# The last group in two halves, the normalised product HN on VectorE, and another order of the steps

### What is the reference?

```python
def ln(x): return (x - mean(x)) / sqrt(var(x) + 1e-5)
h = relu(ln(x)); A = adj + I; s = A.sum(-1) ** -0.5
x = x + (s * A * s.T) @ (h @ W) + b                       # layer 0
h = relu(ln(x))                                           # layer 1
c = bn2(conv17(relu(bn1(h.T @ conv1))))                   # 17 taps along the nodes
xc = relu(c + h.T).T
q = h @ w_se.T + b_se; P = exp(-dist2(q, q)) * mask       # mask = adj
m = P @ relu(h @ w_msg.T + b_msg)
x = x + gru(concat(xc, m), h)                             # gates r, z, tanh
h = relu(ln(x))                                           # layer 2
att = softmax(h @ h.T / sqrt(128)) * adj; att = att / (att.sum(2) + 1e-10)
ctx = upper(att) @ (h @ Wl.T + bl) + diag(att) * (h @ Ws.T + bs) + lower(att) @ (h @ Wr.T + br)
x = x + relu(ln_w * ln(ctx) + ln_b)
h = relu(ln(x)); n = (adj.sum(-1) + 1e-6) ** -0.5         # layer 3
f = (adj @ ((h @ theta) * n)) * n
g = sigmoid(h @ W_t + b_t)
x = x + elu(g * f + (1 - g) * (h @ W_h))
```

### Which lines change?

From its gates on, group 31 is worked as two halves of two graphs, each with its own semaphore counts and its own PSUM banks (`LAST`, `LAST_CTX`). HN, the normalised tile times the degree factor, was four scaled activations on ScalarE with a scale and a bias from GpSimd; it becomes one product of XH3 and the factor on VectorE, as it already was for the last group. The lists of all engines get another order in head, step and tail. (In the step, the lists of TensorE, GpSimd, ScalarE and VectorE are also cut at another place, so that lines moved from the start to the end, or back, with a letter changed only stand one step earlier or later in the text.) The filling of the tail is 62 transposes where it was 94. The full lists of head and tail are left out here.

```diff
...
+def half(k):
+    return Group(GROUPS - 1 + k, (GROUPS - 1) % ROUND, (GROUPS - 1) // ROUND, 2 * k, 2 * k + 2)
...
-        def bank(name):
-            return whole(name).rearrange("p (g n) -> p g n", n=N)
+        def bank(name, g=None):
+            b = LAST[g.second].get(name, BANKS[name]) if g is not None and g.last else BANKS[name]
+            return PS[:, b, :].rearrange("p (g n) -> p g n", n=N)
+        def context(g):
+            if g.last:
+                return PS[:, LAST_CTX[g.second], :].rearrange("p (g n) -> p g n", n=256)[:, :, 0:D + 1]
+            return pair_wide("ctx", D + 1)
...
             def rs3(g):
-                p = g.slot % 2
-                rstd(3, g)
-                pp.tensor_tensor(SC3[:, p], RS[3][:, p], DN[:, g.slot, 8:12], ALU.mult).then_inc(p_sc3, 1)
-                pool.wait_ge(p_sc3, g.n + 1)
-                pp.tensor_tensor(BI3[:, p], NM[3][:, p], SC3[:, p], ALU.mult).then_inc(p_rs[3], 1)
+                rstd(3, g).then_inc(p_rs[3], 1)
...
             def one_step(t):
                 a, b, c, d, e = (nth(t - lag) for lag in range(LAGS))
-                xb(b)
+                rs1(c)
+                di(e)
                 dl(e)
-                di(e)
                 hsd(e)
                 cd(c)
                 rs4(e)
                 pw0(b)
+                adji(b)
                 lnw(e)
-                adji(b)
                 rs2(d)
                 lnb(e)
                 rs3(e)
-                rs1(b)
+                xb(a)
...
+            def affine(g, dst, src, scale, bias, func):
+                for j in g.graphs:
                     last = aa(dst[:, j], src[:, j], func, scale=scale[:, j:j + 1], bias=bias[:, j:j + 1])
                 return last
...
+                affine(g, CH, HSD, RS[4][:, p], NR[4][:, p], ACT.Identity).then_inc(a_ch, 1)
             def xh3(g):
                 p = g.slot % 2
+                if g.has(1):
+                    act.wait_ge(v_hn, g.at)
                 act.wait_ge(p_rs[3], g.n + 1)
-                affine(XH3, X3M[:, p], RS[3][:, p], NR[3][:, p], ACT.Relu).then_inc(a_xh3, 1)
-            def hn3(g):
-                act.wait_ge(p_rs[3], g.n + 1)
-                affine(HN, X3M[:, p], SC3[:, p], BI3[:, p], ACT.Relu).then_inc(a_hn3, 1)
...
             def one_step(t):
                 a, b, c, d, e = (nth(t - lag) for lag in range(LAGS))
+                nmH(c)
+                xh3(e)
+                simA(d)
+                simB(d)
+                xh1(b)
+                xcH(c)
+                h3H(e)
+                q2(c)
                 h1H(b)
                 h1Te(b)
                 c1(b)
-                hn3(e)
                 c1H(b)
                 r(c)
                 g3e(e)
...
                 fh(e)
                 ch(d)
                 sTe(b)
+                exp(b)
                 hp(a)
+                msgr(b)
                 gate(e)
-                exp(b)
-                msgr(b)
                 mE(b)
+                u0e(a)
                 xh2(c)
-                u0e(a)
                 h2H(c)
                 ex(e)
-                nmH(b)
-                xh3(d)
-                simA(c)
-                simB(c)
-                xh1(a)
-                h3H(d)
-                xcH(b)
-                q2(b)
...
+            def ni_t(g):
+                dve.wait_ge(a_q2, g.at + 1)
+                dve.wait_ge(a_r, g.n + 1)
+                vv.scalar_tensor_tensor(Q2[:, g.own], MSG[:, g.own], 1.0, Q2[:, g.own], ALU.add, ALU.mult).then_inc(v_rq, 1)
+                dve.wait_ge(v_rq, g.n + 1)
+                vv.tensor_tensor(Q2[:, g.own], bank("in")[:, g.own], Q2[:, g.own], ALU.add).then_inc(v_ni, 1)
+            def dh_t(g):
+                dve.wait_ge(a_nn, g.n + 1)
+                vv.tensor_tensor(DH[:, g.own], H1T[:, g.slot, g.own], AT[:, g.own], ALU.subtract).then_inc(v_dh01, 1)
+                dve.wait_ge(a_z, g.n + 1)
+                dve.wait_ge(v_dh01, g.n * 2 + 1)
+                vv.scalar_tensor_tensor(DH[:, g.own], TZ[:, g.own], 1.0, DH[:, g.own], ALU.add, ALU.mult).then_inc(v_dh01, 1)
+                dve.wait_ge(v_dh01, g.n * 2 + 2)
+                vv.scalar_tensor_tensor(DH[:, g.own], DH[:, g.own], 0.5, AT[:, g.own], ALU.mult, ALU.add).then_inc(v_dh, 1)
...
+            def hn(g):
+                dve.wait_ge(a_xh3, g.n + 1)
+                vv.tensor_tensor(HN[:, g.own], XH3[:, g.own], per_graph(DN[:, g.slot, 8:12])[:, g.own],
+                                 ALU.mult).then_inc(v_hn, 1)
...
             def one_step(t):
                 a, b, c, d, e = (nth(t - lag) for lag in range(LAGS))
-                deA(d)
-                deB(d)
-                xc(c)
-                hleB(d)
+                diag(d)
+                xcL(c)
                 h3L(e)
-                xcL(c)
                 h1L(b)
                 deg(a)
-                diag(d)
+                hn(e)
                 bn0(a)
                 cc(d)
                 bn4(d)
                 ni(c)
+                s(b)
                 c1L(b)
-                s(b)
                 msgp(b)
                 dh(c)
                 gp(e)
...
                 xm(b)
                 x3(d)
                 bn3(d)
+                x1(a)
                 h2L(c)
-                x1(a)
+                out_(e)
                 bn1(a)
                 nmL(b)
-                out_(e)
+                deA(c)
                 hleA(c)
+                deB(c)
+                xc(b)
+                hleB(c)
...
+                ni_t(half(0))
+                ni_t(half(1))
+                dh_t(half(0))
+                dh_t(half(1))
                 gp(nth(29))
+                x2(half(0))
+                x2(half(1))
+                bn2(half(0))
+                bn2(half(1))
                 mix(nth(29))
                 x3(nth(30))
-                h2L(nth(31))
+                h2L(half(0))
                 bn3(nth(30))
                 out_(nth(29))
+                h2L(half(1))
                 deA(nth(31))
                 hleA(nth(31))
+                diag(half(0))
+                masks_v(half(0))
+                hsd_v(half(0))
                 deB(nth(31))
                 hleB(nth(31))
-                masks_v(nth(31))
-                diag(nth(31))
+                masks_v(half(1))
+                cc(half(0))
+                diag(half(1))
+                bn4(half(0))
+                hsd_v(half(1))
                 h3L(nth(30))
-                hsd_v(nth(31))
-                cc(nth(31))
-                bn4(nth(31))
+                cc(half(1))
+                hn(nth(30))
+                bn4(half(1))
+                ln_v(half(0))
+                x3(half(0))
+                bn3(half(0))
+                ln_v(half(1))
+                x3(half(1))
                 gp(nth(30))
-                ln_v(nth(31))
-                x3(nth(31))
-                bn3(nth(31))
+                bn3(half(1))
                 mix(nth(30))
+                hn(half(0))
+                h3L(half(0))
                 out_(nth(30))
-                hn_v(nth(31))
-                h3L(nth(31))
-                gp(nth(31))
-                mix(nth(31))
-                out_(nth(31))
+                hn(half(1))
+                h3L(half(1))
+                gp(half(0))
+                gp(half(1))
+                mix(half(0))
+                mix(half(1))
+                out_(half(0))
+                out_(half(1))
...
-            def products(name, left, right):
-                for j in range(G):
-                    last = mm(bank(name)[:, j], left(j), right(j), start=True, stop=True)
+            def products(g, name, left, right):
+                for j in g.graphs:
+                    last = mm(bank(name, g)[:, j], left(j), right(j), start=True, stop=True)
...
             def one_step(t):
                 a, b, c, d, e = (nth(t - lag) for lag in range(LAGS))
-                gruN(c)
-                conv1(b)
                 ctx_(d)
                 gruX(c)
                 g3(e)
...
                 cv0(b)
                 sT(b)
                 conv2(b, 1)
+                gruT(c)
                 dist(b)
-                gruT(c)
                 cvM(b)
                 u0(a)
                 conv2(b, 2)
+                y0(a)
                 conv2(b, 3)
                 h2T(c)
-                y0(a)
                 nmp(b)
                 conv2(b, 4)
                 hlA(c)
...
                 cv5(b)
                 gruH(b)
                 h1T(a)
+                gruN(b)
+                conv1(a)
...
+                gruT(half(0))
+                gruT(half(1))
+                warm(4, 20)
+                h2T(half(0))
                 hlA(nth(31))
+                h2T(half(1))
                 hlB(nth(31))
-                warm(0, 12)
+                ctx_(half(0))
                 h3T(nth(30))
-                ctx_(nth(31))
+                ctx_(half(1))
+                warm(4, 8)
+                hg(nth(30))
```

(140 more changed lines are left out.)

479 lines of the change are left out of this document (244 added, 235 removed).

### What does the profiler show before the change?

One profiled execution on the slowest core, in us unless ns is written; L12 is line 12 of the kernel. 1 busy time (PEld: TensorE's weight loads), 2 busy tenths in 40 slices (PEclk: granted clock), 3 DMA queues, 4 the chain that ended last, 5 costly groups with the idle time before them and its releaser, 6 DMA issues.

```text
span 1076.6 us, 21462 instructions
## 1 busy us (share of the span) xinstructions
PE 1016.2 (94%) x7046; PEld 926.8 (86%) x7046; DVE 941.8 (87%) x3150; ACT 785.7 (73%) x1955; POOL 666.5 (62%) x1022
## 2 busy tenths in 40 slices
PE   5999999999999999999999999999999999999974
PEld 5888999888889888889988888998888898888864
DVE  5778999999999999999999999999999999998775
ACT  4566877777777777778777777777777777777653
POOL 6655666666666666666666566666666666666431
PEclk9999999999999999999999999999999999999988
DMA  6100111110111111011111001111101111100000
GB/s 201 31 20 1 30 40 40 41 40 9 33 41 40 40 41 40 1 40 40 41 40 41 23 18 40 40 40 40 40 7 34 41 40 40 40 21 11 11 10 20
DMA packets 69277, 37.95 MB, mean 35 GB/s; under 512 B 2352, under 2 KB 68528, under 8 KB 69168
## 3 DMA queue, kind: packets, MB, share of 16 engines
q1 hardware_dynamic: 69168, 36.59, 11.7%
HBM read 28.19 MB, written 8.39 MB: 34 GB/s over the span
## 4 chain that ended last, share of the span: by engine, by line
PE 63%; DVE 20%; ACT 9%; issue 5%; POOL 3%; DMA 0%; DVEq 0%; SPq 0%; POOLq 0%
PE banks L1563 14%; PE banks L1565 12%; PE banks L1564 12%; PE banks L1575 7%; PE banks L1569 4%; DVE ST L1064 3%; DVE X L1098 3%; PE banks L1774 3%; ACT LRT L725 3%; PE banks L1775 3%; DVE OUT L1311 2%; PE banks L1599 2%; DVE banks L1306 2%; DVE HLR L1206 2%; ACT H2WH L767 1%
## 5 line engine op out<-in xcount | busy, mean ns | idle before, releaser
L1563 PE MATMUL banks<-SH,WHI 128*128 128x256 f32 x576 | 174.1, 302 | 1.5 <-DVE SL L1109 1.5
L1565 PE MATMUL banks<-SH,WLO 128*128 128x256 f32 x576 | 164.3, 285 | 0.0
L1564 PE MATMUL banks<-SL,WHI 128*128 128x256 f32 x576 | 164.1, 285 | 0.0
L668 ACT ACTIVATE XH<-X,NR,RS 128x128 f32<-128x128 f32 x256 | 105.4, 484 | 18.9 <-POOL NR L461 18.5
L1563 PEld LDWEIGHTS banks<-SH,WHI 128*128 128x128 f32 x576 | 108.9, 189 | 2.3 <-issue 2.1
L457 POOL TENSOR_TENSOR VE<-MV,EPS 128x4 f32<-128x4 f32 x96 | 19.3, 201 | 147.9 <-DVE NM L1072 147.9
L1564 PEld LDWEIGHTS banks<-SL,WHI 128*128 128x128 f32 x576 | 109.2, 190 | 0.2
L1565 PEld LDWEIGHTS banks<-SH,WLO 128*128 128x128 f32 x576 | 108.7, 189 | 0.0
L459 POOL TENSOR_TENSOR RS<-VE,MHALF 128x4 f32<-128x4 f32 x96 | 97.5, 1015 | 7.5
L1064 DVE BATCH_NORM_STATS2 ST<-X 128x6 f32<-128x128 f32 x384 | 83.4, 280 | 2.1
L1563 PE MATMUL banks<-SH,SUMH 128*128 128x256 f32 x256 | 75.7, 296 | 0.0
(11 more groups left out here) (197 smaller groups left out, 3758.1 us busy)
## 6 DMA issues: line engine op xcount, KB each, us to landing
X<-in_x SPq DMA_DIRECT2D x32, 256.0 KB, 4.3
ADJ<-in_adj SPq DMA_DIRECT2D x32, 256.0 KB, 4.5
ADJT<-in_adjT SPq DMA_DIRECT2D x32, 256.0 KB, 3.1
out<-OUT SPq DMA_DIRECT2D x32, 256.0 KB, 3.3
X<-in_split_w SPq DMA_DIRECT2D x1, 512.0 KB, 5.4
WSTAGE<-in_split_w SPq DMA_DIRECT2D x1, 512.0 KB, 6.2
X3M<-in_split_w SPq DMA_DIRECT2D x1, 512.0 KB, 7.0
OUT<-in_split_w SPq DMA_DIRECT2D x1, 512.0 KB, 7.8
```

Of the source, the lines that this page charges most:

```text
L668: last = aa(dst[:, j], src[:, j], func, scale=scale[:, j:j + 1], bias=bias[:, j:j + 1])
L1563: mm(o, wh, hi, start=start, stop=False)
L1564: mm(o, wh, lo, start=False, stop=False)
L1565: return mm(o, wl, hi, start=False, stop=stop)
```

### How long did it take before?

| what | value |
| --- | --- |
| time, median of 3 runs | 1079.91 us (1077.05 to 1080.17) |
| the profiled execution: its own time, its span | 1078.36 us, 1076.6 us |
| TensorE (PE) busy | 1016.2 us (94%) |
| VectorE (DVE) busy | 941.8 us (87%) |
| ScalarE (ACT) busy | 785.7 us (73%) |
| GpSimd (POOL) busy | 666.5 us (62%) |
| mean DMA rate | 35 GB/s |

### What was expected?

The prediction took TensorE to bound the repeated steps, busy 194.81 of 200 us. From 1079.9 us it took 5 for the steps, 1 for the head and 4 for the tail: 1070 us, between 1060 and 1080.

### What happened to the run time?

Run time went down by 1.7%.

The kernel after takes 1060.10 us (median of 4 runs, 1058.73 to 1061.98) against 1079.63 us before; the ratio is 0.9825, interval 0.9803 to 0.9847. The profiled execution spans 1056.9 us, 19.7 us less than the one before.

A forecast was written before the change was run, and what follows sets the result against it.

The forecast's parts named there:

- TensorE bounds the steps, and its idle 5.2 us of 200 us are all that an order can win: Repeated steps: TensorE, busy 194.81 us of 200, bounds the kernel; another order can win only the idle 5.2 us.
- gruT between sT and dist covers the wait for LRT of 0.4 us a step: TensorE's repeated step: four transposes of gruT, put between sT and dist, cover the 0.4 us that dist waited.
- deA ahead of hleA needs the same sum of work, so little is credited: Repeated step: deA moves ahead of hleA, but gruH needs both, so their sum of work stays; little credited.
- HN leaves ScalarE for one VectorE product of an estimated 0.70 us, VectorE staying under TensorE: Per group: ScalarE loses 1.92 us, VectorE gains 0.7 us, some 3.5 us per 200 us, staying under TensorE but near.
- 0.2 us net per step, 5 us, and 1 us from the head: Steps and head: 0.2 us net per step over 26 steps gives 5 us, with perhaps 1 us from the head.
- The tail is latency, its pieces halve, 4 us: After the last full group's gates: wide or four-instruction pieces halve, small ones come twice; 4 us off.
- Filling counts nothing: Tail: filling shrinks, but the clock in the last 17 us is already 0.75, so nothing is counted.

### Why the direction and range were right, and the size was half

**The measured outcome and its cause.** 1060.10 us against 1079.63 us, ratio 0.9825. About half, 9.7 us, is the tail of the last group, and there the two halves are the cause, with the order that comes with them: with the last group whole again in the kernel after it took 1069.87 us, the tail 52.5 us and not 43.7. The other half is a step of 31.30 us where it was 31.66. Most of that is the order of the last part of VectorE's step (x1 ahead of h2L, out ahead of bn1, with the two moves on ScalarE and TensorE that make x1 ready): that order alone, in the kernel before, gave a step of 31.39 us and 1073.17 us. Taken back alone in the kernel after, it gave 31.90 us and 1076.06 us, of which some 0.3 us a step are a collision with a wide GpSimd instruction that neither kernel has. The 0.1 us that is left has the size of gruT's move, which alone gave 31.55 us; the two moves by themselves were not run together. The forecast was 1070 us, a gain of 10 us where it was 19.5, and the measured time lies 0.1 us above the lower end of the range, 1060: that the range held was luck.

**TensorE bounds the steps, and its idle 5.2 us of 200 us are all that an order can win.** This held as a bound: TensorE's busy time went from 194.81 to 198.91 us of 200. It wasn't what set the step of the kernel before. Two chains did, which leave TensorE and come back to it at gruH, the GRU's first product with h. One goes from gruH over gruX on TensorE, the gate on ScalarE, Q and the GRU's result on VectorE and CH on GpSimd to X3M, and down VectorE's list to HLR and DE (the attention's projections and weights), for which the next gruH waits. The other stays on TensorE, with dist's wait for its operand LRT, up to the transposes h2T, and comes over ScalarE's H2WH into the same end of VectorE's list; it was 0.17 us the longer. In the kernel after, TensorE's own work is nearly as long as the first: its one listed wait is 0.16 us a step, and gruH starts 0.23 us behind the product ahead of it, where 0.13 is usual and 0.76 was before. The Trainium skill, page "Perfetto Trace Analysis", section "Identifying the Most-Contended Engine", holds that matmul busy time is a poor measure of how near TensorE is to its limit, and the busy time of the weight loads a better one. The trace agrees: for the same products matmul busy time per step went from 30.8 to 31.1 us while the step got shorter, and that of the weight loads stayed at 28.1 and 28.2 us.

**gruT between sT and dist covers the wait for LRT of 0.4 us a step.** This step failed in what it was worth. It covered the wait, but the move alone took 1077.66 us (ratio 0.998) and the step only went to 31.55 us, because TensorE then waited 6.6 us of 600 for DH, the tile that gruT reads. x1 started 0.09 us sooner in the step, and that is what the step gained. The Trainium skill, page "Perfetto Trace Analysis", section "Optimization Strategy", advises to find the gaps on the most contended engine and to let what they wait for start sooner. Here the two gaps were worth very different amounts: without the one behind DE, 0.48 us a step, the step was 0.27 us shorter, and without the one behind LRT, 0.39 us a step, 0.11 us; the gap behind LRT, 7.5 us of 600 before, was still 7.4 us in the kernel whose step had fallen to 31.39 us.

**deA ahead of hleA needs the same sum of work, so little is credited.** Right for those two by the rows (DE and HLR take 0.4 and 0.95 us in either order; the pair was not swapped alone), and it looked at too little: the pieces in front of them were in the loop too. h2L stood ahead of x1 and waited some 0.17 us for ScalarE's H2WH, a wait too short to be listed, and bn1 stood directly behind x1, whose tile it reads, which cost 0.12 us. With x1 in front, and h2L and out behind it, both are gone. From X3M to the end of HLR and DE it is 8.28 us where it was 8.58.

**HN leaves ScalarE for one VectorE product of an estimated 0.70 us, VectorE staying under TensorE.** The size was right, 0.73 us measured when moved alone; the sum made of it was not. The forecast had 3.5 us more of VectorE's work in 200 us, but 200 us are 6.3 steps, so 0.7 us a step are 4.4, and measured were 5.3 (183.45 to 188.71 us). ScalarE lost 1.6 us a step, not 1.92. As a gain it was nothing: alone it took 1082.68 us, ratio 1.0029, because ScalarE was not what the loop waited for, while 0.2 us of the product fell ahead of Q. Most of the 0.2 us was slack further on (H2WL started 0.06 us later). Whether it is worth anything within the whole change was not tried.

**0.2 us net per step, 5 us, and 1 us from the head.** The steps' term was mis-sized, 0.36 us a step, and its reason was wrong; the head gave nothing that the traces show (gruH of the sixth group starts at 193.1 us, before 193.3).

**The tail is latency, its pieces halve, 4 us.** The mechanism was right, the size was off: 9.7 us, of which 8.8 go when the last group is made whole. The forecast charged the small pieces twice. They are done twice, but those of one half run while the other engines work on the other, so the chain pays them nearly once. From the start of CH to the end it was 24.4 us; from the second half's CH it is 17.5 us, and the first half's had started 3.0 us ahead of it. Halved pieces were indeed more than half, 0.44 us for 0.70 and 0.89 for 1.66.

**Filling counts nothing.** Off by a little: the whole last group with 82 more filling transposes had the clock at 0.93 and 1.00 in two stretches where it had been 0.77 and 0.89, and took 1067.37 us, not 1069.87. Its tail was still 51.6 us.

### What carries over to other kernels?

Where engines with fixed lists hand work to each other in a repeated step, look for the loops that return to the same place one step later, and compare them: taking a wait away shortens the step only as far as the loop that it lies on is the longest, and the pieces to move or shorten are all those on it, also those with waits too short to be listed. Keep an instruction that reads the tile just written from standing directly behind its writer, if another can go between. Take a piece from one engine to another only if the first is on the loop. In a tail that is one chain, work the last group in halves from the point at which it runs alone: what shrinks is every wide piece, and the small ones hide behind the other half.

### What did the runs show of the hardware?

- A wait of TensorE cost more than the idle time that the profile names. Before gruH, in the timeline of TensorE of the kernel before, idle is 0.48 us, but from the start of the product ahead of it 0.77 us pass, where its neighbours follow each other in 0.12 to 0.13:

```profile
825.59 0.28 PE L1564 MATMUL banks<-SL,WHI 128*128 128x256 f32 x1
825.71 0.28 PE L1565 MATMUL banks<-SH,WLO 128*128 128x256 f32 x1
826.48 0.47 PE L1563 MATMUL banks<-H1H,WHI 128*128 128x512 f32 x1 [0.48 <-DVE DE L1211]
```

- Half as many columns took 0.61 of the time on VectorE, not half: HN, a product of two fp32 tensors in SBUF, took 0.42 us with 256 columns and 0.68 us with 512, and OUT, which reads one of its tensors from PSUM, 0.42 and 0.69 us. The Trainium skill, page "VectorE: DVE Perf Modes", section "The TRN2 errata — SBUF-src ops pay a fixed extra latency per instruction", has a fixed term of 151 cycles beside one cycle per element for a sum of two fp32 tensors; by it, as an estimate from that page, 256 and 512 columns take 0.42 and 0.69 us, and for HN this trace agrees within 2%.

- A small VectorE instruction took longer beside a wide one of GpSimd. From 200 to 800 us of the kernel before, the instruction NM<-ST on 128x4 elements took 0.33 us at the median, and never under 0.31, in the 39 cases with a GpSimd instruction of 284 to 512 columns beside it, and 0.17 us, never above 0.172, in the 58 others. In the run with VectorE's old order in the kernel after, where it met GpSimd's XB in each step, it took 0.45 us, and the instruction behind it started 0.29 us later.
